# Last stage's query projections of groups two to four as three products of rounded halves, the low halves made on GpSimd

**Trace summary.** The page is one execution under the profiler, slowest core; times in us unless marked ns, Lnnn a source line. Parts: engine busy times, 40 slices in busy tenths (PEclk is TensorE's granted clock), DMA queues, the critical chain, the costliest instruction groups (busy, mean ns, idle before and its releaser), DMA issues.

```text
span 525.3 us, 10379 instructions; the slowest of 8 cores (519.8 to 525.3 us)
## 1 busy us (share of the span) xinstructions
PE 495.9 (94%) x3500; PEld 445.4 (85%) x3500; DVE 395.7 (75%) x983; ACT 335.5 (64%) x816; POOL 255.4 (49%) x276
## 2 busy tenths in 40 slices
PE   1988989999999999999999999999999999999986
PEld 1777879989989899898889899999999998577764
DVE  4797788477697796897987555888998896766551
ACT  2686777575686886987785446667676672344462
POOL 1208394153194584555643003777778774324340
PEclk9999999999999999999999999999999999999998
DMA  6543100300300702100003213999788730000000
GB/s 194 151 137 101 40 2 2 98 4 0 102 2 1 222 1 62 41 0 1 2 18 94 91 41 111 295 289 279 238 264 253 251 106 5 1 1 1 1 2 17
DMA packets 24599, 46.23 MB, mean 88 GB/s; under 512 B 3666, under 2 KB 17388, under 8 KB 24548
## 3 DMA queue, kind: packets, MB, share of 16 engines
q1 hardware_dynamic: 24548, 45.58, 28.2%
HBM read 45.35 MB, written 0.22 MB: 87 GB/s over the span
## 4 chain that ended last, share of the span: by engine, by line
PE 76%; DVE 11%; ACT 4%; issue 4%; DVEq 2%; POOL 1%; DMA 1%; ACTq 0%; POOLq 0%
PE g_banks L65 8%; PE g_banks L67 7%; PE g_banks L66 7%; PE l_psO L65 5%; PE l_psP L657 4%; PE l_psO L67 4%; PE l_psO L66 4%; PE e_psY L65 3%; PE l_psJ L65 3%; PE l_psJ L66 3%; PE l_psJ L67 3%; PE e_psY L67 2%; PE e_psY L66 2%; PE l_psJ L1454 2%; PE l_psJ L698 2%
## 5 line engine op out<-in xcount | busy, mean ns | idle before, releaser
L2168 POOL TENSOR_TENSOR e_gl<-e_gf,e_gh 128x212 fp32r<-128x212 f32 x56 | 48.4, 866 | 55.7 <-ACT e_gh L1996 55.5
L854 ACT ACTIVATE l_pr<-l_pr,l_nm 120x964 f32<-120x964 f32 (+4 forms) x56 | 56.0, 999 | 20.4 <-DVE l_nm L1040 20.4
L1040 DVE CUSTOM_DVE_ANT_0 l_pr<-g_banks,g_mask 120x964 f32<-120x964 f32 (+3 forms) x48 | 55.2, 1150 | 12.6 <-PE g_banks L67 12.4
L65 PE MATMUL l_psO<-l_pth,l_vh 128*128 128x240 f32 (+1 forms) x192 | 56.6, 295 | 1.0 <-DVE l_ptl L1046 0.8
L862 ACT ACTIVATE l_pth<-l_psP 128x480 fp32r<-128x480 f32 (+2 forms) x78 | 39.7, 543 | 27.6 <-PE l_psP L657 27.5
L66 PE MATMUL g_banks<-e_xtl,e_uhi 128*128 128x212 f32 x200 | 55.4, 277 | 0.0
L67 PE MATMUL g_banks<-e_xth,e_ulo 128*128 128x212 f32 x200 | 55.4, 277 | 0.0
L65 PE MATMUL g_banks<-e_xth,e_uhi 128*128 128x212 f32 x200 | 55.3, 276 | 0.0
L66 PE MATMUL l_psO<-l_ptl,l_vh 128*128 128x240 f32 (+1 forms) x192 | 53.1, 277 | 0.0
L67 PE MATMUL l_psO<-l_pth,l_vl 128*128 128x240 f32 (+1 forms) x192 | 53.1, 276 | 0.0
L65 PE MATMUL l_psJ<-l_wh,l_xh 128*128 128x256 f32 (+2 forms) x140 | 46.2, 330 | 2.3 <-ACT l_m L808 1.1
(11 more groups left out here) (319 smaller groups left out, 1618.8 us busy)
## 6 DMA issues: line engine op xcount, KB each, us to landing
g_w_raw<-in_w_experts SPq DMA_DIRECT2D x28, 768.0 KB, 6.4
c_w_raw<-in_w_experts SPq DMA_DIRECT2D x8, 384.0 KB, 8.0
c_raw<-in_w_qkv_c SPq DMA_DIRECT2D x8, 328.0 KB, 6.7
l_wraw<-in_w_qkv_b SPq DMA_DIRECT2D x4, 512.0 KB, 4.5
l_woraw<-in_w_o_b SPq DMA_DIRECT2D x4, 512.0 KB, 6.4
l_wraw<-in_w_qkv_a SPq DMA_DIRECT2D x4, 512.0 KB, 7.4
l_woraw<-in_w_o_a SPq DMA_DIRECT2D x4, 512.0 KB, 5.3
c_lr<-in_lora SPq DMA_DIRECT2D x12, 112.0 KB, 5.4
```

Source lines behind the costliest of these rows:

```text
L65: pe.matmul(out, wh, xh, start=start, stop=False)
L854: act.activation(x, x, ACT.Exp, scale=-1.0, bias=nm[0:r, c:c + 1], accum_out=rs[0:r, s:s + 1]).then_inc(probs, 1)
L1040: dve.tensor_tensor_reduce(out=pr[0:r, s % NPR, 0:n], in0=psS[0:r, 0:n], in1=m, scale=-1.0, scalar=BIG, op0=ALU.add, op1=ALU.min, accum_ou ...
L2168: pool.tensor_tensor(gl[:, n % RG, :], gf[:, n % G4, :], gh[:, n % RG, :].bitcast(F32), ALU.subtract).then_inc(g_lo, 1)
```

**Old kernel.**

| what | us |
|---|---|
| time, median of 3 runs (lowest, highest) | 525.28 (525.03, 525.4) |
| profiled execution, its own time | 527.05 |
| its span, slowest core (all cores) | 525.3 (519.8 to 525.3) |
| TensorE busy over the span | 495.9 (94%) |
| VectorE busy | 395.7 (75%) |
| ScalarE busy | 335.5 (64%) |
| GpSimd busy | 255.4 (49%) |
| 475 to 515 us: TensorE, VectorE, ScalarE, GpSimd busy | 37.3, 21.1, 21.9, 17.2 |

**Reference program.**

```python
xn = _layernorm(x, axis=-1)                       # x: 1 x 1024 x 256
s = _L1_attn_ref(xn, wq, wk, wv, wo)
g = _silu(_L1_ffn_ref(xn, ...))
x = x + s * g

def _L1_attn_ref(x, wq, wk, wv, wo):
    q = (x @ wq).reshape(B, S, 16, 128)           # 16 heads, four to a group
    k = (x @ wk).reshape(B, S, 4, 128)
    v = (x @ wv).reshape(B, S, 4, 16)
    q = apply_rope(q, cos, sin)
    k = apply_rope(k, cos, sin)
    ...
    scores = jnp.einsum('bhqd,bhkd->bhqk', q, k) / np.sqrt(128) + mask
    attn = jax.nn.softmax(scores, axis=-1)
    out = jnp.einsum('bhqk,bhkd->bhqd', attn, v)
    return out.reshape(B, S, 256) @ wo
```

**Change tried.** In rounds 4 to 9 a projection in float32 becomes three products of rounded halves (type F32R): high x high, high x low, low x high. ScalarE rounds the input once (at step -3) and each half of a group's weights (128 x 512, two to a group) at the steps of `Q_SPLIT`; GpSimd subtracts the rounded from the plain to make the low halves, at the same steps, after that step's addition and share. `multiply` waits for both low halves of its group before its first product.

```diff
--- before.py
+++ after.py
@@ -1279,6 +1279,8 @@
     TURN_AT = [-6, -5, -4, -2, 5, 10, 12, 17, 20, 24]
     AHEAD = {1: 0, 2: 1}
     ADD_ON_VECTOR = (4, 8)
+    X_SPLIT, Q_SPLIT = -3, {-2: (1, 0), -1: (1, 1), 7: (2, 0), 8: (2, 1), 14: (3, 0), 15: (3, 1)}
+    Q_ROUNDS = 4
     round_at = {s: r for r, s in enumerate(ROUND_AT)}
     turn_at = {s: r for r, s in enumerate(TURN_AT)}
     VALUES_AT, LOGITS, SHIFT, ROUTE = -4, -6, -5, (-4, -2, -1, 0)
@@ -1347,6 +1349,9 @@
         nm, rs, rr = S.sb("nm", [P, 2 * NPR]), S.sb("rs", [P, S_]), S.sb("rr", [P, S_])
         of = S.sb("of", [P, REP, NS])
         th, gf = S.sb("th", [P, NS]), S.sb("gf", [P, GF, NS])
+        xfh, xfl = S.sb("xfh", [P, KT, NS], F32R), S.sb("xfl", [P, KT, NS], F32R)
+        wqh, wql = S.sb("wqh", [P, 2, KT, GW], F32R), S.sb("wql", [P, 2, KT, GW], F32R)
+        xf_hi, xf_lo, wq_hi, wq_lo = S.sem("xf_hi"), S.sem("xf_lo"), S.sem("wq_hi"), S.sem("wq_lo")
         R = router_buffers(S)
         psS, psP = G["banks"][0:2], [G["banks"][2], S.ps("psP1")]
         psO, psU, psY, psJ = S.ps("psO"), S.ps("psU"), S.ps("psY"), S.ps("psJ")
@@ -1448,6 +1453,14 @@
                     pe.wait_ge(x_out, NX)
                 elif r not in AHEAD:
                     pe.wait_ge(halves, r if r > 3 else 1)
+                if r >= Q_ROUNDS:
+                    pe.wait_ge(xf_lo, 1)
+                    pe.wait_ge(wq_lo, KT * kind)
+                    for k in range(KT):
+                        mm = split3(pe, round_bank(r)[0:n, 0:GW], xfh[:, k, o:o + n], xfl[:, k, o:o + n], wqh[:, kind % 2, k, :],
+                                    wql[:, kind % 2, k, :], k == 0, k == KT - 1)
+                    mm.then_inc(product, 1)
+                    return
                 for k in range(KT):
                     if (r, k) == (1, 1):
                         turn_x(1)
@@ -1604,6 +1617,12 @@
                     x = act.activation(dst, src, ACT.Copy)
                 x.then_inc(d_out, 1)
 
+            def query_weights(g, k):
+
+                if g > 2:
+                    act.wait_ge(product, 2 + 2 * (g - 1))
+                act.activation(wqh[:, g % 2, k, :], C["raw"][:, k, CHUNKS[2 + g]], ACT.Copy).then_inc(wq_hi, 1)
+
             def gate_tanh(e):
                 act.wait_ge(up_s, e + 1)
                 if e:
@@ -1630,6 +1649,10 @@
                     heads_out(ends[s - LAG - 1])
                 if expert_at(GATE_AT, s) is not None:
                     gate_tanh(expert_at(GATE_AT, s))
+                if s == X_SPLIT:
+                    act.activation(xfh[:], xf[:], ACT.Copy).then_inc(xf_hi, 1)
+                if s in Q_SPLIT:
+                    query_weights(*Q_SPLIT[s])
                 if s == END - 3:
                     act.wait_ge(y_out, E)
                     for t, (_, n) in enumerate(SLOTS):
@@ -1763,6 +1786,14 @@
                     add(round_at[s])
                 if 0 <= s - 1 < S_:
                     share(s - 1)
+                if s == X_SPLIT:
+                    pool.wait_ge(xf_hi, 1)
+                    pool.tensor_tensor(xfl[:], xf[:], xfh[:].bitcast(F32), ALU.subtract).then_inc(xf_lo, 1)
+                if s in Q_SPLIT:
+                    g, k = Q_SPLIT[s]
+                    pool.wait_ge(wq_hi, KT * (g - 1) + k + 1)
+                    pool.tensor_tensor(wql[:, g % 2, k, :], C["raw"][:, k, CHUNKS[2 + g]], wqh[:, g % 2, k, :].bitcast(F32),
+                                       ALU.subtract).then_inc(wq_lo, 1)
 
 
 def layer0_experts(nc, G, a, C, L):
```

**After the run.** The edit cost 1.1% of the run time.

| what | before, us | after, us |
|---|---|---|
| time, median (lowest, highest) | 525.26 (525.03, 525.4), 4 runs | 530.78 (529.84, 531.96), 4 runs |
| ratio to before | | 1.0107 (1.0086 to 1.0127) |
| profiled execution, its own time | 527.05 | 531.96 |
| its span, slowest core (all cores) | 525.3 (519.8 to 525.3) | 530.2 (525.4 to 530.2) |
| TensorE busy over the span | 495.9 | 494.7 |

The kernel is slower by 1.07%, 5.6 us. TensorE's busy time fell by 1.2 us. (In the table ahead of the prediction ScalarE's 21.9 should read 21.8.)

A forecast was written before the change was run, and what follows sets the result against it. The prediction took TensorE to set the pace in the last stage, with GpSimd working strictly in order. From 525.3 us, products -2.3, waits +5.0 and absorption -1.4 gave 526.6 us, range 524.2 to 528.6 us.

The forecast's parts named there:

- The second group's conversions fall in the routing part, where GpSimd is idle, and cost little: Last stage, routing part: subtractions and rounding copies for the second group meet an idle GpSimd; little cost, no figure given.
- The clock was given no term: Last stage: the sum 525.3 - 2.3 + 5.0 - 1.4 counts products, waits and absorption, nothing for TensorE's clock.
- A quarter to a third of the waits is absorbed: Later in the last stage: TensorE's short idle times, set by ScalarE and VectorE, absorb 1.4 of 5.0 us.
- Waits of rounds 6 and 8: Third and fourth group: TensorE waits for low halves queued on GpSimd, 2.9 and 2.1 us, together 5.0 us.
- Saving of the products: TensorE, last stage: six rounded products replace four float32 passes, 0.35 to 0.44 us less a round, 2.3 us summed.
- The rival that stood against the forecast: Low halves ready in time or waits swallowed by later idle time: about 523.6 us; faster by over 0.2% given 0.15.

The follow-up runs named there:

- the products alone: The change with GpSimd's subtractions left out and the high halves standing in for the low ones: 524.16 us, ratio 0.9975 to before.

**Why the prediction was wrong.**

The kernel was forecast at 526.6 us and took 530.8 us: 5.6 us more than before, where 1.3 were forecast. The direction was right, the size was not. The main cause of the measured 1.07%: two pairs of subtractions on GpSimd come too late for rounds 6 and 8, TensorE waits up to 2.54 and 1.30 us for them, and on six of the eight cores its clock then falls to half for a while. With these pairs moved to earlier steps and nothing else changed the kernel took 526.3 us, 1.0026 of before: 4.3 us of the 5.6 were gone. The second cause, 2.0 us, is a delay of VectorE in the routing part.

- **"The second group's conversions fall in the routing part, where GpSimd is idle, and cost little": this step failed.** GpSimd was idle, but VectorE was the chain there. A cast of 16 elements took 1.20 instead of 0.17 us and an addition of two elements 1.13 instead of 0.16 us, each until a GpSimd subtraction was over: 2.0 us. With the conversions made and unused the kernel took 1.0043 of before (+2.3 us); moving them ahead of the routing part, with the later ones already moved, brought 1.0026 down to 0.9988, 2.0 us. The Trainium skill, page "SBUF — State Buffer", section "Who interferes with whom", says that VectorE and GpSimd share a port pair under an exclusive lock, that a tensor-tensor operation with both inputs in SBUF contends there with GpSimd's reads and a cast can in a two-port mode, the later one then being blocked for the whole instruction, and that the order of issue decides who waits. The addition agrees; that the cast ran in such a mode no run here shows, only that it was held up alike.
- **The clock was given no term: this step failed too.** Lost time was counted as idle time alone. On the slowest core TensorE was busy 2.46 of 5 us ahead of round 6, and then ran at the granted clock of 0.50 and 0.60 for two stretches of 5 us; between the start of round 6 and that of round 7 that core fell another 3.3 us behind, with no wait in it. With float32 products in the idle places, whose result is thrown away, and the low halves ready as late as ever, all eight cores kept the full clock from 445 to 505 us and the kernel took 1.0069 instead of 1.0107 of before: 2.0 us for the clock, by intervals that just meet. The traces leave less doubt: with the throwaway products all eight cores reach round 9 within 59.16 to 59.22 us of the stage's start, without them within 59.23 to 63.38 us. The Trainium skill, page "TensorE: Matmul & The Clock Gate", section "What's actually happening", says that the throttled state is the default and activity releases it; the fillers that do no useful work agree with it. Core 1 before the change already showed 0.66 in the stretch from 515 to 520 us, behind a stretch in which TensorE was busy 4.01 of 5 us.
- **"A quarter to a third of the waits is absorbed": borne out on the cores that kept their clock.** With the late subtractions left in place and only the earlier conversions moved, five cores waited 3.8 to 3.9 us and lost no clock up to round 9; they started it 2.9 to 3.0 us later than with the products alone, so about a quarter was absorbed. In the change as made two cores show the same 2.9 us, with VectorE's 2.0 us taken off; on the other six the loss of clock covers it up.
- **Waits of rounds 6 and 8, forecast 2.9 and 2.1 us: right in place, too long.** They were 2.54 and 1.30 us on the slowest core. The subtraction was taken at 1.60 us from layer 0; in this stage it takes 1.26 us. Net of what is absorbed 3.6 us were forecast and 2.9 us came.
- **Saving of the products, forecast 2.3 us: too large.** With the high halves in place of the low ones, so without GpSimd's work, the kernel came to 0.9975 of before, -1.3 us. The price of a round was right, about 0.34 us less. But it was counted six times, and each core gained only three such steps, 1.0 us, up to the rotary addition behind round 9: behind rounds 6 and 8 TensorE waited 0.53 and 0.54 us for the rotary addition that the turn needs, where it had waited 0.21 and 0.20 us before, and round 4 brought no lead either. TensorE is busy nearly all the time there and still does not set the pace in every round.

The terms, each from a comparison of its own: products -1.3, VectorE's delay +2.0, waits +2.9, clock +2.0, together 5.6 as measured. That they agree to the tenth is partly luck, since the ratios leave the products uncertain by about 0.5 us and the clock by about 1.5 us. Of the 4.2 us that the forecast missed, 2.0 are VectorE's delay, 2.0 the clock and 1.0 the products, and the waits came 0.7 us cheaper.

The rival that stood against the forecast, that the low halves would be ready in time and the kernel take 523.6 us, describes a kernel that was then run: with every conversion moved it took 524.6 us, 0.9988 (0.9976 to 1.0). Part of the saving is missing there because a rounding copy on ScalarE, moved as well, stands ahead of an activation that VectorE waits for; round 9 starts 0.4 us later by it.

**What to carry to other kernels.**

Work given to an idle engine is judged by who else is on the chain at that moment: here a GpSimd subtraction of 1.26 us held a VectorE instruction of 0.17 us for 1.20 us, and a wait of TensorE for such work cost its clock besides. Before adding such work, find the steps where GpSimd's next task is not yet ready and no chain runs over VectorE, and put it a few steps ahead of its use; here the same instructions cost 1.07% in one place and nothing measurable in another. Give the clock a term of its own behind every new wait of TensorE, and take it for the slowest core. Count a saving only for the rounds in which the engine that is made faster sets the pace: six rounds cheaper by 0.34 us brought 1.0 us.

**What the runs showed of the hardware.**

- The same wait does not cost every core its clock, and the slowest of the eight sets the time. After the change all eight cores lost clock somewhere between 460 and 505 us, with granted clocks of 0.50 to 0.90 over such stretches of 5 us. With only the first conversions moved all eight waited 3.8 to 3.9 us, and three lost clock: those without a loss reached round 9 after 57.23 to 57.30 us of the stage, the other three after 58.61, 58.67 and 61.45 us.
- Throwaway products in the waits kept the clock and cost nothing else that the traces show: with them all eight cores reached round 9 after 59.16 to 59.22 us, without them the two cores that kept their clock from 475 to 505 us after 59.23 and 59.25 us.
- In the routing part VectorE's delay left TensorE idle for 2.15 us on core 1 with the conversions made and not used, and seven of eight cores then lost clock between 460 and 475 us, which cost them 0.6 to 0.8 us up to round 9 (57.59 to 57.75 against 56.96 us). With the later groups moved five cores lost clock there and reached round 9 no later than the other three, but for one by 0.3 us. With the products alone the same idle time was 0.15 us and no core lost any.
- VectorE's search instructions (MAX8, FIND_INDEX8) kept their length, 0.24 us for two and 0.16 us, beside GpSimd's subtraction of the input; the cast and the addition behind them did not.
- GpSimd's subtraction of 128 x 512 elements took 1.26 us in the last stage and 1.55 to 1.60 us in layer 0, so a duration from another stage is a bound, not a price.
